# One interleaved list of steps for the last attention's second half and both halves of the last expert layer

**Profiler page.** The page is one execution under the profiler, slowest core; times in us unless marked ns, Lnnn a source line. Parts: engine busy times, 40 slices in busy tenths (PEclk is TensorE's granted clock), DMA queues, the critical chain, the costliest instruction groups (busy, mean ns, idle before and its releaser), DMA issues.

```text
span 582.4 us, 5449 instructions
## 1 busy us (share of the span) xinstructions
PE 423.6 (73%) x1740; PEld 222.5 (38%) x1740; DVE 277.8 (48%) x674; ACT 202.5 (35%) x644; POOL 55.3 (10%) x52
## 2 busy tenths in 40 slices
PE   3968876998996556775789948512549878586796
PEld 3668864554442234443443325311111122232332
DVE  2453437337656467565422244364665334345243
ACT  1547634241000288784743321000003454131211
POOL 4034471110000000000000010010000000000000
PEclk9989989999998785866685775555555989597889
DMA  8940000220004358330000000004040000000000
GB/s 285 344 117 1 0 2 0 56 62 0 1 0 90 122 159 194 88 87 1 1 1 1 0 0 1 0 7 83 7 92 3 2 4 1 0 0 0 19 1 18
DMA packets 31942, 26.91 MB, mean 46 GB/s; under 512 B 2434, under 2 KB 30291, under 8 KB 31780
## 3 DMA queue, kind: packets, MB, share of 16 engines
q1 hardware_dynamic: 30296, 25.75, 16.6%
q10 hardware_dynamic: 1618, 0.82, 0.5%
HBM read 23.86 MB, written 2.58 MB: 45 GB/s over the span
## 4 chain that ended last, share of the span: by engine, by line
PE 54%; DVE 17%; ACT 11%; issue 8%; DMA 6%; POOL 2%; SPq 1%; POOLq 0%; DVEq 0%; ACTq 0%
PE psO L1055 9%; ACT probs L1851 6%; PE psS L1080 5%; PE psO L1097 3%; DMA parts_scratch<-parts 3%; PE psT L846 3%; PE psS L1043 2%; PE psO L863 2%; PE psS L823 2%; DVE xn L1364 2%; POOL rstd L2078 2%; PE psT L1183 2%; ACT pT L1738 2%; DMA early<-parts_scratch 2%; PE psS L940 2%
## 5 line engine op out<-in xcount | busy, mean ns | idle before, releaser
L1851 ACT ACTIVATE probs<-scores_sb,negmax 128x154 f32<-128x154 f32 x136 | 61.3, 559 | 59.3 <-DVE negmax L1394 50.6
L1055 PE MATMUL psO<-pT,experts 128*128 128x512 f32 x128 | 63.2, 623 | 0.0
L1549 DVE TENSOR_TENSOR pT<-psS,xnT 128x1024 f32<-128x1024 f32 x32 | 38.6, 1223 | 31.6 <-PE psS L1043 28.6
L2078 POOL TENSOR_TENSOR rstd<-vareps,expo 128x4 f32<-128x4 f32 x16 | 16.1, 1008 | 370.3 <-DVE vareps L1359 370.3
L846 PE MATMUL psT<-const,probs 128*128 128x128 f32 x192 | 39.2, 339 | 4.6 <-ACT pT L1738 4.3
L1080 PE MATMUL psS<-xnT,experts 128*128 128x512 f32 x72 | 37.4, 650 | 0.0
L940 PE MATMUL psS<-keyed,early 113*128 113x308 bf16 x64 | 19.6, 424 | 23.8 <-DMA early<-parts_scratch 14.9
L1435 DVE TENSOR_REDUCE negmax<-psS 128x4 f32<-128x616 f32 x32 | 24.2, 795 | 25.8 <-PE psS L940 25.2
L1738 ACT ACTIVATE xnT<-psT 128x512 f32<-128x512 f32 x16 | 9.6, 600 | 77.3 <-PE psT L1157 77.3
L846 PEld LDWEIGHTS psT<-const,probs 128*128 128x128 f32 x192 | 31.9, 214 | 8.3 <-ACT pT L1738 7.7
L1055 PEld LDWEIGHTS psO<-pT,experts 128*128 128x128 f32 x128 | 24.6, 198 | 22.5 <-issue 19.4
(11 more groups left out here) (256 smaller groups left out, 722.7 us busy)
## 6 DMA issues: line engine op xcount, KB each, us to landing
bias<-in_fside SPq DMA_DIRECT2D x8, 1232.0 KB, 7.5
early<-parts_scratch SPq DMA_DIRECT2D x28, 128.0 KB, 4.0
experts<-in_w_exp SPq DMA_DIRECT2D x1, 2048.0 KB, 11.3
parts_scratch<-parts SPq DMA_DIRECT2D x12, 128.0 KB, 2.3
sq<-in_sq SPq DMA_DIRECT2D x1, 704.0 KB, 12.6
phi<-in_phi SPq DMA_DIRECT2D x1, 616.0 KB, 11.6
experts<-in_w1T SPq DMA_DIRECT2D x1, 576.0 KB, 4.1
experts<-in_w3T SPq DMA_DIRECT2D x1, 576.0 KB, 5.1
```

Source lines behind the costliest of these rows:

```text
L1055: last = mm(psO[:, :], w_exp0[:, e, :], weighed[n % 4][:, i, :], start=e == 0, stop=e == E0 - 1)
L1549: v.tensor_tensor(weighed[n % 4], src, xnT[q % 2][:, :].unsqueeze(1).broadcast_to([128, 2, HT]), ALU.mult).then_inc(s_free[S_USE[q, n][0]], 1)
L1851: last = a(probs[:, ring, :, g], src[:, g, 0:SK], ACT.Exp, bias=negmax[:, ring, g:g + 1], accum_out=totals[:, g:g + 1])
L2078: g.tensor_tensor(rstd[:, :], vareps[:, :], expo[:, :], ALU.pow).then_inc(rstd_ready, 1)
```

**Old kernel.**

| | before |
|---|---|
| median of 3 runs | 585.85 us (580.42 to 587.21) |
| the profiled execution: time | 584.34 us |
| the profiled execution: span | 582.4 us |
| TensorE matmul busy | 423.6 us (73%) |
| VectorE busy | 277.8 us (48%) |
| ScalarE busy | 202.5 us (35%) |
| GpSimd busy | 55.3 us (10%) |
| mean granted TensorE clock | 0.794 of full speed |
| last chain: TensorE / VectorE / ScalarE / issue | 54% / 17% / 11% / 8% |

**Reference program.**

```python
def _L3_xattn_ref(hidden_states, context, attention_mask, q_w, q_b, k_w, k_b, v_w, v_b):
    ...
    scores = jnp.einsum('bhqd,bhkd->bhqk', q, k) / jnp.sqrt(jnp.float32(HD))
    mask = (attention_mask > 0)[:, None, None, :]
    scores = jnp.where(mask, -jnp.inf, scores)
    probs = jax.nn.softmax(scores, axis=-1)
    ctx = jnp.einsum('bhqk,bhkd->bhqd', probs, v)
    ...

def _L3_ffn_ref(x, gate_w, expert_bias, w1, b1, w2, b2, w3, b3, sw1, sb1, sw2, sb2, sw3, sb3):
    ...
    logits = xf @ gate_w.T
    scores = jax.nn.sigmoid(logits)
    biased = logits + expert_bias.astype(logits.dtype)[None, :]
    _, topk_idx = jax.lax.top_k(biased, TOP_K)
    topk_w = jnp.take_along_axis(scores, topk_idx, axis=-1)
    topk_w = topk_w / (topk_w.sum(-1, keepdims=True) + 1e-10)
    gatew = (jax.nn.one_hot(topk_idx, E, dtype=xf.dtype) * topk_w[..., None]).sum(1)
    y = jnp.zeros_like(xf)
    for e in range(E):
        h = jax.nn.silu(xf @ w1[e].T + b1[e]) * (xf @ w3[e].T + b3[e])
        y = y + gatew[:, e:e + 1] * (h @ w2[e].T + b2[e])
    hs = jax.nn.silu(xf @ sw1.T + sb1) * (xf @ sw3.T + sb3)
    y = y + hs @ sw2.T + sb2
    return y.reshape(Bv, Sv, Dv)

...
x = x + jnp.tanh(g_xattn[3]) * _L3_xattn_ref(_layernorm(x, axis=-1), ctx_1024, ...)
x = x + jnp.tanh(g_ffn[3]) * _L3_ffn_ref(_layernorm(x, axis=-1), ...)
```

**Change tried.** The steps from the tail of attention half 12 to the end are taken out of the general walk and written as one list, `last_steps`, that every engine goes through. In it the units of half 14 start between the products with the values of attention half 13, the end of half 13 stands behind the third unit of half 14, and the layer norm, the gating and the first units of half 15 stand between the last units of half 14. The gating is a generator with two `yield`s, so that VectorE does it in three pieces. All four groups of scores of half 13 now come ahead of its products with the values. The sum of half 15 goes to `psM` instead of `psO`.

```diff
--- before.py
+++ after.py
-    elif where == 0:
-        yield "exps", 13, 0
-        yield "exps", 13, 1
-    elif where == 1:
-        yield "values", 13, 0
-        yield "exps", 13, 2
-    elif where == 2:
-        yield "values", 13, 1
-        yield "exps", 13, 3
-        yield "values", 13, 2
-    elif where == "tail":
-        yield "values", 13, 3
-        yield "finish", 13, 0
-
-
-def first_pass(first, last):
+
+
+def last_steps():
+    yield from attn3_steps(12, "tail")
+    yield "stats", 14, 0
+    yield "exps", 13, 0
+    yield "exps", 13, 1
+    yield "exps", 13, 2
+    yield "norm", 14, 0
+    yield "turn", 14, 0
+    yield "exps", 13, 3
+    yield "logits", 14, 0
+    yield "values", 13, 0
+    yield "unit", 14, 0
+    yield "values", 13, 1
+    yield "unit", 14, 1
+    yield "values", 13, 2
+    yield "values", 13, 3
+    yield "gating", 14, 1
+    yield "gating", 14, 2
+    yield "hidden", 14, 0
+    yield "gates", 14, 0
+    yield "out", 14, 0
+    yield "unit", 14, 2
+    yield "finish", 13, 0
+    yield "spread", 14, 1
+    yield "shares", 14, 0
+    yield "spread", 14, 2
+    yield "hidden", 14, 1
+    yield "stats", 15, 0
+    for n in range(2, F3N - 1):
+        if n == 4:
+            yield "turn", 15, 0
+        if n == 5:
+            yield "logits", 15, 0
+        yield "unit", 14, n + 1
+        yield "spread", 14, n + 1
+        yield "hidden", 14, n
+        yield "out", 14, n - 1
+        if n == 2:
+            yield "norm", 15, 0
+        if n in (5, 6):
+            yield "gating", 15, n - 4
+    yield "unit", 15, 0
+    yield "gates", 15, 0
+    yield "hidden", 14, F3N - 1
+    yield "out", 14, F3N - 2
+    yield "unit", 15, 1
+    yield "hidden", 15, 0
+    yield "out", 14, F3N - 1
+    yield "sum", 14, 0
+    yield "out", 15, 0
+    yield "shares", 15, 0
+    yield "spread", 15, 1
+    yield "end", 14, 0
+    yield "unit", 15, 2
+    yield "hidden", 15, 1
+    yield "spread", 15, 2
+    for n in range(2, F3N - 1):
+        yield "unit", 15, n + 1
+        yield "hidden", 15, n
+        yield "spread", 15, n + 1
+        yield "out", 15, n - 1
+    yield "hidden", 15, F3N - 1
+    yield "out", 15, F3N - 2
+    yield "out", 15, F3N - 1
+    yield "sum", 15, 0
+    yield "end", 15, 0
...
-def walk(head, tail, stats, turn, project, rest):
+def walk(head, tail, stats, turn, project, rest, finale):
 
 
 
     turn(0)
     project(0)
-    for q in range(HALVES):
+    for q in range(13):
         if q == 12:
             tail(q - 1)
         head(q)
         if q > 0 and q != 12:
             tail(q - 1)
         for i, part in enumerate((stats, turn, project)):
-            if q + 1 < HALVES:
-                part(q + 1)
+            part(q + 1)
             rest(q, i)
-    tail(HALVES - 1)
+    finale()
...
-        {"attn": TILES, "attn3": 1}.get(kind(q), 0)))}
+        {"attn": TILES, "attn3": 1, "moe3": q - 14}.get(kind(q), 0)))}
...
                 key = ("gb", q, n)
+                wait_t_read(pe, ("gates", q))
                 bank = begin_t(key)
                 end_t(mm(bank[:, :], pair_sel[:, n - 1, :], gT_b, start=True, stop=True), key)
...
                 if n == 0:
                     wait_s_read(pe, q, 0)
-                    pe.wait_ge(o_free, O_USE[q, 0])
+                    if q == 14:
+                        pe.wait_ge(o_free, O_USE[q, 0])
+                    else:
+                        pe.wait_ge(m_free, M_USE[q, 0])
                 else:
                     wait_t_read(pe, ("gb", q, n))
                 src = h3[:, 0, :] if n == 0 else hg[:, n % 2, :]
-                last = mm(psO[:, :], w2T[:, n, :], src, start=n == 0, stop=n == F3N - 1)
-                last.then_inc(o_full if n == F3N - 1 else y_done, 1)
+                last = mm(sum3(q), w2T[:, n, :], src, start=n == 0, stop=n == F3N - 1)
+                last.then_inc(y_done if n < F3N - 1 else o_full if q == 14 else m_full, 1)
+
+            def gates3(q):
+                key = ("gates", q)
+                bank = begin_t(key)
+                pe.wait_ge(gate_ready, q - 14 + 3)
+                for tt in range(TILES):
+                    last = nc.tensor.transpose(bank[0:3 * E3, 128 * tt:128 * tt + 128], gate_parts[:, q % 2, tt, :],
+                                               ident)
+                end_t(last, key)
+
+            def shares(q):
+                wait_t_read(pe, ("gates", q))
+                mm(sum3(q), b2_exp[:, :], gT, start=False, stop=False)
+
+            def moe3_end(q):
+                key = ("fin", q)
+                bank = begin_t(key)
+                if q == 14:
+                    pe.wait_ge(o_free, O_USE[q, 0] + 1)
+                else:
+                    pe.wait_ge(m_free, M_USE[q, 0] + 1)
+                for tt in range(TILES):
+                    last = nc.tensor.transpose(bank[:, 128 * tt:128 * tt + 128], oT3[:, 128 * tt:128 * tt + 128], ident)
+                end_t(last, key)
 
...
-                elif k == "moe3":
-                    if part == 0:
-                        moe3_out(q, 0)
-                        key = ("gates", q)
-                        bank = begin_t(key)
-                        pe.wait_ge(gate_ready, q - 14 + 3)
-                        for tt in range(TILES):
-                            last = nc.tensor.transpose(bank[0:3 * E3, 128 * tt:128 * tt + 128],
-                                                       gate_parts[:, q % 2, tt, :], ident)
-                        end_t(last, key)
-                        wait_t_read(pe, key)
-                        mm(psO[:, :], b2_exp[:, :], gT, start=False, stop=False)
-                        gate_spread(q, 1)
-                    for n in moe3_units(part):
-                        moe3_unit(q, n + 1)
-                        gate_spread(q, n + 1)
-                        if n > 1:
-                            moe3_out(q, n - 1)
...
+
+            def finale():
+                for what, q, n in last_steps():
+                    if what == "score_max":
+                        score_max(q, n)
+                    elif what == "maxima":
+                        turn_maxima(q)
+                    elif what == "exps":
+                        scores3(q, n)
+                    elif what == "values":
+                        values3(q, n)
+                    elif what == "finish":
+                        finish3(q)
+                    elif what == "turn":
+                        turn(q)
+                    elif what == "logits":
+                        project(q)
+                    elif what == "gates":
+                        gates3(q)
+                    elif what == "shares":
+                        shares(q)
+                    elif what == "unit":
+                        moe3_unit(q, n)
+                    elif what == "spread":
+                        gate_spread(q, n)
+                    elif what == "out":
+                        moe3_out(q, n)
+                    elif what == "end":
+                        moe3_end(q)
 
             prepare0()
-            walk(head, tail, lambda q: None, turn, project, rest)
+            walk(head, tail, lambda q: None, turn, project, rest, finale)
...
                 v.tensor_scalar(vareps[:, :], meanvar[:, :, 1], 1e-5, None, ALU.add).then_inc(eps_added, 1)
+
+            def norm(q):
+                xs = x[:, TILES * (q % 2):TILES * (q % 2) + TILES, :]
                 dve.wait_ge(rstd_ready, q + 1)
                 if q > 0:
                     wait_t_full(dve, ("ln", q - 1))
@@ -1364,6 +1425,10 @@
                     last = v.tensor_scalar(xn[:, tt, :], xs[:, tt, :], meanvar[:, tt, 0:1], rstd[:, tt:tt + 1],
                                            ALU.subtract, ALU.mult)
                 last.then_inc(xn_ready, 1)
+
+            def stats_norm(q):
+                stats_of(q)
+                norm(q)
 
...
                 for tt in range(TILES):
                     tick(v.max(top8[:, tt, :], l[:, tt, :]))
+                yield
                 settle()
                 for tt in range(TILES):
                     tick(v.max_index(idx8[:, tt, :], top8[:, tt, :], l[:, tt, :]))
@@ -1508,6 +1565,7 @@
                                          ALU.is_equal))
                 settle()
                 link(v.tensor_tensor(hit[:, 0, :, 0:ne], hit[:, 0, :, 0:ne], hit[:, 1, :, 0:ne], ALU.add))
+                yield
                 dve.wait_ge(exp_out, EXP_OUT[q])
                 g = gate[:, q % 2, :, 0:ne]
...
                 if n == 0 and q == 15:
-                    dve.wait_ge(y_done, F3N - 1)
+                    dve.wait_ge(y_done, 1)
                 if n >= 2:
                     wait_t_read(dve, ("gb", q, n - 1))
+                elif n == 1 and q == 15:
+                    wait_t_read(dve, ("gb", 14, F3N - 1))
                 v.scalar_tensor_tensor(dst.rearrange("p (g c) -> p g c", g=2), slot(q, n)[:, 2:4, :], b3,
...
 
-                if n >= 3:
```

(119 more changed lines are left out.)

150 lines of the change are left out of this document (31 added, 119 removed).

**After the run.** The edit saved 4.7% of the run time.

The changed kernel takes 557.84 us (554.45 to 559.49, four runs) beside 585.71 us (580.42 to 587.21, four runs) before: a ratio of 0.9528, interval 0.9484 to 0.9571, or 27.6 us less (25 to 30). The prediction was 566 us with a range of 559 to 576.

The account below looks back on a forecast made before the run. TensorE was taken to set the pace from 500 us wherever not starved. Waits of 15.6 us and clock of 9.2 us made 24.8 us at most; less about 5, about 20 remained: 566 us, range 559 to 576.

Parts of the forecast that it names:

- The idle time: TensorE's waits at half 14's start (8.6 us) and for gated products, mostly behind half 15's gating (7.0): nearly all 15.6 go.
- The clock: Lowered TensorE clock behind the gaps, five slices from 500 us: full clock there is worth 9.2 us together.
- The step that failed: About 5 us, an estimate, taken off the 24.8 us for half 13's early scores and delays on VectorE, leaving about 20.
- a sum that was called the most there could be: Waits of 15.6 us and clock of 9.2 us from 500 us on: 24.8 us at most.
- the scores of half 13 without products with the values between them: In attention half 13, TensorE waits for ScalarE's exponentials and may lose clock; part of the about 5 us taken off.
- the ends and the gating pieces between the units: Set between units, they still delay some products on VectorE, busy half of the time; part of the about 5 us.
- the interleaving of units and the cutting of the gating: Units of both halves around half 15's gating, no longer in one piece on VectorE, against its 5.7 us wait.

**Why the prediction had the way right and the size too small.**

The main cause is the order of the steps. In the 110.84 us from the end of attention half 12 to the last transposes, TensorE stood idle 23.5 us, mostly behind VectorE's work for another half; in the changed kernel it is idle 6.6 us of 84.61. The other part is its clock: the same products are busy 87.4 us before and 78.0 after. With the order of before put back into the changed kernel at six places (scores and values of half 13, its end with half 15's norm, half 15's gating in one piece, the seam between halves 14 and 15, half 14's gates, half 15's transposes) it took 584.57 us, ratio 1.0026 (0.9987 to 1.0064) to before.

- **The idle time: the size was right, the terms in part.** The forecast took 15.6 us from two waits for VectorE, at the start of half 14 and behind the gating of half 15. From the last product with half 13's values to the end of the span, idle time fell by 15.6 us, from 23.5 to 7.9. It isn't the same 15.6: 3.3 us of waits for VectorE are left there (1.7, 1.4 and 0.2), and in return 3.4 us of waits for ScalarE went, which the forecast put at nothing (2.3 us at the gates of both halves, 0.9 at the end of half 14 and 0.2 at the end of half 13). That the total came out equal is luck.
- **The clock: right in mechanism, near in size.** The forecast took 9.2 us, the busy time of five slices behind the gaps times the share that the clock lacked. From the last product with half 13's values on, busy time fell by 8.3 us, from 67.4 to 59.1, and ahead of it by another 1.0, which wasn't forecast. That the low clock comes from standing still was only read from the order of gaps and slices; it is shown by 16 useless products put into three gaps of the kernel before: it took 578.81 us instead of 586.54, ratio 0.9872 (0.983 to 0.9914), and the clock behind the first gap was 1.00 instead of 0.54. The Trainium skill says in "TensorE: Matmul & The Clock Gate", "What's actually happening", that throttled is the default state and activity releases it. The trace agrees with that behind the first gap, where activity in place of a pause kept the clock at 1.00.
- **The step that failed: about 5 us taken off a sum that was called the most there could be.** The sum of waits and clock, 24.8 us, lay 1.4 us under the 26.2 us that the stretch gave. The 5 us were set aside for two things. The first was the scores of half 13 without products with the values between them, which should make TensorE wait and lose clock. They gained 2.2 us instead (24.04 us to 21.81 from the end of half 12 to the last product with half 13's values); with the old order of scores, values and first units put back alone, that part took 24.80 us and the kernel 561.98 us. The rows that say why are in the trace of the kernel before (start, us, and in brackets the idle time before):

```profile
474.27 0.63 PE L1157 MATMUL psT<-const,xn 128*128 128x128 f32 x4 [2.77 <-DVE xn L1364]
474.83 1.78 PE L989 MATMUL psO<-pT,keyed 128*32 128x512 f32 x8
476.54 1.93 PE L993 MATMUL psO<-pT,vr 32*32 32x512 f32 x8
480.70 1.06 PE L989 MATMUL psO<-pT,keyed 128*32 128x512 f32 x8
```

With two groups of scores ahead, TensorE stood 2.8 us before the norm's transposes, and the next 16 products ran at about half speed (1.78 and 1.93 us for two groups of eight, 1.06 at full clock). A third group fills this time. TensorE does wait more for ScalarE's exponentials, 1.1 us in all instead of 0.3, as forecast; but that is 0.6 us at most at a time, it stands only 0.5 us before the norm's transposes, and its clock is 1.00.

The second thing was the ends and the gating pieces between the units. They cost about what was set aside for both: waits of 1.4 and 0.2 us behind the end of half 13, 0.9 in half 15's gating and 0.8 behind the end of half 14, and 1.7 us of clock behind the first, 5.0 us in all. But the sum had left out the waits for ScalarE that also went, 3.4 us, and about 0.8 us of clock (8.3 and 1.7 are 10.0, where 9.2 were counted). So the stretch adds up to 24.8 + 3.4 + 0.8 - 5.0 + 2.2 = 26.2 us. The wait for the norm and these waits for ScalarE stood in the same view of the kernel before as the two that were used (total us, times, longest):

```profile
PE psT L1157 <- DVE xn L1364: 2.8, 1, 2.8
PE psO L1215 <- ACT experts L1738: 2.3, 2, 1.2
PE psT L1264 <- ACT bias L1988: 1.7, 2, 0.9
```

- **The pieces of the gating.** The forecast counted the interleaving of units and the cutting of the gating as one. With the gating in one piece again and all else kept, the kernel took 563.67 us, and the wait behind half 15's logits was 5.8 us, as before the change: the cutting alone carries 6.8 us of the stretch in that trace. The end of attention half 13 and half 15's norm ahead of half 14's first products alone cost 6.4 us of it (564.06 us).
- **The seam of the two halves was left out as a place of its own.** With half 14's last products, sum and end first, and half 15's first two units and gates behind them, the kernel took 558.24 us beside 557.84, and the stretch was 0.8 us longer; without a lucky clock in that trace it would be some 2.5 us, an estimate. The place of these units costs 2.5 us more of the stretch when the rest is also as before.
- **The range.** Its lower end lay 1.2 us above the measured median. With the deduction left out, the sum gives 585.85 - 24.8 = 561 us, inside the range, and the medians lie 27.9 us apart. Of the other 3 us, 1.4 lie in the stretch (26.2 instead of 24.8); the rest is no more than single runs of one kernel differ by (554.45 to 559.49 us).

Put back one at a time, the order of the scores, the end of half 13, the gating in one piece and the seam come to 2.9 + 6.4 + 6.8 + 0.8 = 16.9 us of the stretch, the four together to 18.6 us; part of the difference is that the changed kernel lost 1.7 us to the clock at one place where the kernel with the seam put back didn't.

**What to carry to other kernels.**

Where one engine sets the pace and the others have half their time free, go through its longest waits and ask what the engine that it waits for was doing: a long list of small operations for another half, in front of the one result that is awaited, is worth cutting into pieces even if its total stays the same. Count such a gap twice, once as idle time and once as the busy time behind it times what the clock lacks. Before a charge is taken off for a reordering, look whether the order of before had waits at that very place, and go through the short waits too before a sum is called the most there can be: here 3.4 us of them went unasked.

**What the runs showed of the hardware that wasn't expected.**

- Useless work made a kernel faster: 14.2 us of filler products in three gaps took 7.7 us off 586.54 us. They didn't hold the clock everywhere: behind the third gap, where waits of 0.9 and 1.2 us stayed around 2.7 us of filler, four products still took 3.34 us instead of 1.98.
- The clock isn't settled by the order of instructions alone. With the same instructions and waits around it (1.4 us and 0.2 us), the same group of four products took 3.64 us in the changed kernel's trace and 1.98 us in that of the kernel with the seam put back, which differs from it only some 20 us later. A single trace can so be off by some 1.7 us at one place.
